# Linear attention plus a mixture of experts on one core: weights loaded in parts, tables made at one time, six sequences' attention before the expert tiles

### Which function is being tuned?

```
xn  = layernorm(x)                              # x: 16 sequences x 512 rows x 128
# linear attention, 16 heads of 8, causal
q, k = elu(xn Wq) + 1, elu(xn Wk) + 1;  v = xn Wv
att  = (causal sum of q k v) / (causal sum of q k)  @ W_out
# mixture of 32 experts, 4 chosen per row
t   = rmsnorm(xn) * norm_scale
w   = softmax(top4(t @ gate_w.T + gate_b))
ffn = sum over the 4: w * (swiglu(t @ w1 + b1) @ w2 + b2)
out = x + att + (xn + ffn)
```

### What was edited?

- The first part of x is loaded ahead of the constants, and VectorE waits for the constants after it has measured that part.
- The weights, one load of 6,176 KB before, are loaded in eight parts, one behind each of the first eight sequences' stores.
- Behind group 0 only its counts are read; the tables of both groups are made together behind group 1, with operations on both groups at once.
- `EARLY` goes from 5 to 6: one more sequence's attention runs in front of the tiles, one less behind them.
- `FINISH_ORDER` becomes `GATHER_ORDER`, and the places at which sequences are weighed and added follow.

```diff
-EARLY = 5
+EARLY = 6
-FINISH_ORDER = (0, 1, 2, 3, 4, 5, SEQS - 2, 6, 7, SEQS - 1, *range(8, SEQS - 2))
+FINISH_ORDER = GATHER_ORDER
...
         def weighed_in(p):
-            return {EARLY: (2, 3), 8: (SEQS - 2, 6), 9: (7,), 10: (SEQS - 1,)}.get(
-                p, () if p < EARLY else (p - 2,) if p < 8 else (p - 3,))
+            return {EARLY: (2, 3), 7: (4, 5), 10: (SEQS - 2,), 11: (SEQS - 1, 8)}.get(
+                p, () if p < EARLY else (p - 2,) if p < 10 else (p - 3,))
...
+            load_x(0)
             sp.dma_start(cst[:], consts).then_inc(c_loaded, 16)
...
-            for i in range(XLOADS):
-                sp.dma_start(cols(xres, i, part * L)...
+            for i in range(1, XLOADS):
+                load_x(i)
...
-            sp.dma_start(W[:], weights).then_inc(w_loaded, 16)
...
             with sp.Fori(0, GSEQ // 2) as i:
                 for u in range(2):
                     store_xc(i * 2 + u, u)
+                    part = W[:, ds(i * (2 * W_PART) + u * W_PART, W_PART)]
+                    sp.dma_start(part, weights[:, ds(i * (2 * W_PART) + u * W_PART, W_PART)]).then_inc(w_loaded, 16)
...
             def tables(g):        # tensor
                 pe.matmul(TABB[:, 0:NE], ones[:], carry[:], start=True, stop=True).then_inc(cnt_done, 1)
-                if g:
-                    for b in range(2):
-                        project_kv(0, 0, b)
-                pe.wait_ge(tab_step, (g + 1) * TAB_STEPS)
-                pe.transpose(TABB[0:1, P:2 * P], tcol[:, 6:7], ident)
-                pe.transpose(TABB[0:1, 2 * P:3 * P], tcol[:, 7:8], ident).then_inc(tabT_done, 1)
+                if g < GROUPS - 1:
+                    pe.wait_ge(cnt_read, g + 1)
+                    return
+                for b in range(2):
+                    project_kv(0, 0, b)
+                pe.wait_ge(tab_step, TAB_STEPS)
+                for k in range(2 * GROUPS):
+                    m = pe.transpose(TABB[0:1, k * P:(k + 1) * P], tcol[:, 5 + k // GROUPS, k % GROUPS:k % GROUPS + 1], ident)
+                m.then_inc(tabT_done, 1)
...
             def tables(g):        # vector
-                TT(cnt_pad, TABB[:, 0:NE], eseg, ALU.add)
-                TS(ti[:, 0, :], TABB[:, 0:NE], float(FT - 1), None, ALU.add).then_inc(tab_step, 1)
+                TT(cnt_pad[:, g, :], TABB[:, 0:NE], eseg, ALU.add)
+                TS(ti[:, 0, g, :], TABB[:, 0:NE], float(FT - 1), None, ALU.add).then_inc(cnt_read, 1)
+                dve.wait_ge(cnt_read, g + 1)
+                dve.tensor_copy(padtab[0:1, g * NE:(g + 1) * NE], cnt_pad[0:1, g, :]).then_inc(pads_ready, 1)
+                dve.memset(carry[:], 0.0).then_inc(carry_ready, 1)
+                if g < GROUPS - 1:
+                    return
...
             measure(0)
+            dve.wait_ge(c_loaded, 48)
+            dve.tensor_copy(stri[:], cst[:, C_STRI:C_STRI + P])
+            TS(gatew[:], prm[:, P_GATE:P_GATE + NE], prm[:, P_NS:P_NS + 1], None, ALU.mult).then_inc(consts_ready, 1)
             scales(0)
```

More of the change, by code:

```diff
@@ L51 @@
 OV = E + 1
+W_PART = NE * WROW // GSEQ
 SK = 2 * L
@@ L146, in build @@
         sidx = sb("sidx", [P, SEQS * TPS * TOPK], I32)
-        tf = sb("tf", [P, 8, NE])
-        ti = sb("ti", [P, 2, NE], I32)
-        tcol = sb("tcol", [P, 8])
+        tf = sb("tf", [P, 7, GROUPS, NE])
+        ti = sb("ti", [P, 2, GROUPS, NE], I32)
+        tcol = sb("tcol", [P, 7, GROUPS])
         padtab = sb("padtab", [1, GROUPS * NE], I32)
@@ L213, in build @@
         max_free, rank_step, place_step = sems("max_free rank_step place_step")
-        tab_step, cnt_done, tabT_done, pads_ready, tabs_ready, gidx_ready = sems(
-            "tab_step cnt_done tabT_done pads_ready tabs_ready gidx_ready")
+        tab_step, cnt_done, tabT_done, cnt_read, pads_ready, tabs_ready, gidx_ready = sems(
+            "tab_step cnt_done tabT_done cnt_read pads_ready tabs_ready gidx_ready")
         pads_done = [sem(f"pads_done{g}") for g in range(GROUPS)]
@@ L234, in build @@
         (fin_stored,) = sems("fin_stored")
-        LN_STEPS, TOP_STEPS, TAB_STEPS = 16, 11, 10
+        LN_STEPS, TOP_STEPS, TAB_STEPS = 16, 11, 9
         AHEAD = 2
@@ L314, in _, with load_x @@
         def _(sp):
+            part = SEQS // XLOADS
+            def load_x(i):
+                sp.dma_start(cols(xres, i, part * L).rearrange("p (t e) -> p t e", e=E),
+                             x_d[:, i * part * TPS:(i + 1) * part * TPS, :]).then_inc(x_loaded[i], 16)
+            load_x(0)
             sp.dma_start(cst[:], consts).then_inc(c_loaded, 16)
@@ L322, in _ @@
                 sp.sem_inc(y_stored[q], 16)
-            part = SEQS // XLOADS
-            for i in range(XLOADS):
-                sp.dma_start(cols(xres, i, part * L).rearrange("p (t e) -> p t e", e=E),
-                             x_d[:, i * part * TPS:(i + 1) * part * TPS, :]).then_inc(x_loaded[i], 16)
+            for i in range(1, XLOADS):
+                load_x(i)
             sp.wait_ge(fills_ready, 1)
@@ L402, in _ @@
                     sp.wait_ge(scattered[g][u], 16 * TPS * TOPK * GSEQ // 2)
-                sp.wait_ge(tabs_ready, g + 1)
+                sp.wait_ge(tabs_ready, 1)
                 for i in range(LAG):
@@ L603, in _ @@
                 if s == 0:
-                    act.wait_ge(w_loaded, 16)
+                    act.wait_ge(w_loaded, 16 * GSEQ)
                     act.wait_ge(c_loaded, 48)
@@ L609, in _ @@
             act.wait_ge(bias_ready, 1)
-            act.wait_ge(tabs_ready, GROUPS)
+            act.wait_ge(tabs_ready, 1)
             def weights_in(n, q, col):
@@ L740, in tables @@
                 pe.matmul(TABB[:, 0:NE], ones[:], carry[:], start=True, stop=True).then_inc(cnt_done, 1)
-                if g:
-                    for b in range(2):
-                        project_kv(0, 0, b)
-                pe.wait_ge(tab_step, (g + 1) * TAB_STEPS)
-                pe.transpose(TABB[0:1, P:2 * P], tcol[:, 6:7], ident)
-                pe.transpose(TABB[0:1, 2 * P:3 * P], tcol[:, 7:8], ident).then_inc(tabT_done, 1)
-                pe.wait_ge(tabs_ready, g + 1)
+                if g < GROUPS - 1:
[7 more added lines that the diff above has]
+                m.then_inc(tabT_done, 1)
+                pe.wait_ge(tabs_ready, 1)
             def project_kv(s, u, b):
@@ L930, in _ @@
                 dve.memset(vx[u][:, :, E:OV], 1.0)
-            dve.wait_ge(c_loaded, 48)
-            dve.tensor_copy(stri[:], cst[:, C_STRI:C_STRI + P])
-            TS(gatew[:], prm[:, P_GATE:P_GATE + NE], prm[:, P_NS:P_NS + 1], None, ALU.mult).then_inc(consts_ready, 1)
             dve.sem_inc(rank_read, SLOTS)
@@ L1083, in tables @@
                 last_places((g + 1) * GSEQ - 1, SLOTS - 1)
-                c = g * TAB_STEPS
-                cnt_pad, nt, tend, tstart, past, skipped, off = (tf[:, i, :] for i in (0, 1, 2, 3, 4, 5, 6 + g))
-                expert, before, used, local, inside = (tcol[:, i:i + 1] for i in range(5))
+                cnt_pad, nt, tend, tstart, past, skipped, off = (tf[:, i, :, :] for i in range(7))
+                expert, before, used, local, inside, first, col = (tcol[:, i, :] for i in range(7))
@@ new lines, in tables @@
+                dve.memset(carry[:], 0.0).then_inc(carry_ready, 1)
+                if g < GROUPS - 1:
+                    return
+                j2 = jcol.broadcast_to([P, GROUPS])
+                TS(ti[:, 1, :, :], ti[:, 0, :, :], FT.bit_length() - 1, None, ALU.logical_shift_right).then_inc(tab_step, 1)
+                dve.wait_ge(tab_step, 1)
+                dve.tensor_copy(nt, ti[:, 1, :, :]).then_inc(tab_step, 1)
+                dve.wait_ge(tab_step, 2)
+                for k in range(GROUPS):
+                    scan = dve.tensor_tensor_scan(tend[:, k, :], ones_e[:], nt[:, k, :], 0.0, ALU.mult, ALU.add)
@@ L1098, in tables @@
+                scan.then_inc(tab_step, 1)
+                dve.wait_ge(tab_step, 3)
                 TT(tstart, tend, nt, ALU.subtract)
                 TS(past, tend, jcol, None, ALU.is_le).then_inc(tab_step, 1)
-                dve.wait_ge(tab_step, c + 5)
+                dve.wait_ge(tab_step, 4)
                 TT(skipped, past, nt, ALU.mult)
@@ L1103, in tables @@
                 dve.tensor_reduce(expert, past, AX.X, ALU.add).then_inc(tab_step, 1)
-                dve.wait_ge(tab_step, c + 6)
+                dve.wait_ge(tab_step, 5)
                 dve.tensor_reduce(before, skipped, AX.X, ALU.add)
                 TS(used, expert, float(NE), None, ALU.is_lt).then_inc(tab_step, 1)
-                dve.wait_ge(tab_step, c + 7)
-                TT(local, jcol, before, ALU.subtract).then_inc(tab_step, 1)
-                dve.wait_ge(tab_step, c + 8)
+                dve.wait_ge(tab_step, 6)
+                TT(local, j2, before, ALU.subtract).then_inc(tab_step, 1)
+                dve.wait_ge(tab_step, 7)
                 STT(inside, local, float(FT), used, ALU.mult, ALU.mult)
[L1111 to L1117, removed]
```

(11 more changed lines are left out.)

### What did one profiled run look like?

How to read it: one execution, slowest core, us unless ns; L and a number is a source line. 1 busy time by engine, 2 the same in 40 slices (tenths; PEclk the granted TensorE clock), 3 DMA queues, 4 the chain that set the end, 5 groups by cost and what they waited for, 6 DMA issues and landing times.

```text
span 760.5 us, 18983 instructions
## 1 busy us (share of the span) xinstructions
PE 687.7 (90%) x5350; PEld 592.1 (78%) x5350; DVE 657.7 (86%) x1808; ACT 515.6 (68%) x1419; POOL 521.2 (69%) x516
## 2 busy tenths in 40 slices
PE   0749989889998999999999999999799999999992
PEld 0426656579897899889898889999688898989981
DVE  5778989877886899999999988988679999999995
ACT  1638858437222898989999999999765585555542
POOL 0077777777777777776706777774777777777772
PEclk9977989999999999999999999999999999999996
DMA  7833356264222667777757777777532333333222
GB/s 253 336 142 121 120 196 237 108 232 148 98 80 81 200 216 221 225 222 219 220 177 212 221 216 223 222 227 210 163 108 64 103 107 109 97 93 91 65 64 66
DMA packets 100672, 123.83 MB, mean 163 GB/s; under 512 B 16864, under 2 KB 82784, under 8 KB 100448
## 3 DMA queue, kind: packets, MB, share of 16 engines
q1 hardware_dynamic: 84192, 89.09, 36.7%
q0 software_dynamic: 16384, 33.59, 14.6%
HBM read 60.48 MB, written 62.13 MB: 161 GB/s over the span
## 4 chain that ended last, share of the span: by engine, by line
PE 51%; POOL 21%; issue 10%; DVE 8%; DMA 6%; ACT 1%; SPq 1%; DVEq 0%; POOLq 0%; ACTq 0%
POOL W L453 13%; PE ob L894 10%; PE kvb L884 10%; PE bank L887 10%; POOL xr L453 6%; PE bank L877 5%; PE bank L795 5%; DMA spill<-xc 2%; POOL routing L453 2%; PE ob L812 2%; DMA xres<-x 1%; DMA xin<-expert_rows 1%; PE bank L785 1%; PE kvb L754 1%; SPq L325 1%
## 5 line engine op out<-in xcount | busy, mean ns | idle before, releaser
L433 POOL DMA_INDIRECT expert_rows<-xr,sidx x256 | 259.9, 1015 | 120.1 <-issue 81.0
L453 POOL DMA_INDIRECT xr<-expert_out,gidx x128 | 126.9, 991 | 68.0 <-issue 38.4
L894 PEld LDWEIGHTS ob<-wslot,tiles_c 128*128 128x128 f32 x768 | 110.1, 190 | 17.2 <-DVE tiles_c L1255 3.9
L453 POOL DMA_INDIRECT W<-expert_out,gidx x96 | 101.7, 1059 | 29.2 <-issue 29.2
L894 PE MATMUL ob<-wslot,tiles_c 128*128 128x128 f32 x768 | 117.6, 276 | 0.5 <-DVE tiles_c L1255 0.5
L884 PE MATMUL kvb<-tiles_a,wslot 128*128 128x256 f32 x384 | 115.6, 383 | 0.0
L887 PE MATMUL bank<-tiles_a,wslot 128*128 128x256 f32 x384 | 114.7, 380 | 0.0
L1244 DVE TENSOR_SCALAR tiles_b<-kvb,wslot 128x256 f32<-128x256 f32 x192 | 92.6, 482 | 23.5 <-PE kvb L884 22.5
L615 ACT ACTIVATE wslot<-W 128x386 f32 x192 | 100.4, 523 | 0.3 <-issue 0.3
L1247 DVE TENSOR_SCALAR tiles_c<-bank,wslot 128x256 f32<-128x256 f32 x192 | 92.7, 483 | 0.4 <-PE bank L887 0.4
L621 ACT ACTIVATE tiles_a<-bank 128x256 f32<-128x256 f32 x192 | 73.2, 382 | 21.3 <-PE bank L887 16.3
(11 more groups left out here) (163 smaller groups left out, 1325.6 us busy)
## 6 DMA issues: line engine op xcount, KB each, us to landing
xin<-expert_rows SPq DMA_DIRECT2D x192, 128.0 KB
expert_out<-yo SPq DMA_DIRECT2D x192, 128.0 KB
expert_rows<-zeros SPq DMA_DIRECT2D x66, 128.0 KB, 18.2
spill<-xc SPq DMA_DIRECT2D x28, 256.0 KB
xc<-spill SPq DMA_DIRECT2D x28, 256.0 KB, 3.3
W<-weights SPq DMA_DIRECT2D x1, 6176.0 KB, 18.5
expert_rows<-xr,sidx POOLq DMA_INDIRECT x256
out<-xres SPq DMA_DIRECT2D x16, 256.0 KB
```

Of the source, the lines that this page charges most:

```text
L433: pool.indirect_dma_start(out=xs[g][:, :], out_offset=bass.IndirectOffsetOnAxis(ap=sidx[:, n:n + 1], axis=0), in_=xr[:, s * L + t * E:s * ...
L453: pool.indirect_dma_start(out=yg[buf][:, c * E:(c + 1) * E], out_offset=None, in_=yd[s // GSEQ][:, :], in_offset=bass.IndirectOffsetOnAxis ...
L894: m = pe.matmul(YB[q % 2][:, i * E:(i + 1) * E], hid[q % 2][:, i * P:(i + 1) * P], wslot[q][:, 2 * FF:2 * FF + E], start=True, stop=True)
```

### What were the times without the change?

| | |
|---|---|
| median of three runs | 759.74 us (759.36 to 762.21) |
| the profiled execution | 762.3 us, span 760.5 us |
| PE busy | 687.7 us (90%) |
| DVE busy | 657.7 us (86%) |
| ACT busy | 515.6 us (68%) |
| POOL busy | 521.2 us (69%) |
| chain that ended last | PE 51%, POOL 21%, issue 10%, DVE 8%, DMA 6% |

### Did it help?

Run time went up by 1.4%.

The changed kernel takes 770.33 us (median of four runs, 768.18 to 772.21) beside 759.58 us before: a ratio of 1.014 with a 95% interval of 1.0111 to 1.017. The profiled execution took 769.96 us, with a span of 767.8 us beside 760.5.

A forecast was written before the change was run, and what follows sets the result against it. The prediction took the tail's 160 back-to-back GpSimd gathers, starting at a fixed place in the expert tiles, to bound the kernel: 759.7 + 17.3 (early sequence) - 8 (routing) - 1 (gathers) = 768 us, range 763 to 771.

The forecast's parts named there:

- The end stands at a fixed distance behind the tiles: Tail: 160 gathers, 213.7 us, start after sequence 1's adds in the expert tiles; shifting the tiles' start shifts the end equally.
- One early sequence costs 17.3 us: In front of the expert tiles: one more sequence of attention, TensorE busy throughout, adds 17.3 us.
- The gathers of the tail would take 1 us less: Tail: the last gathers run closer to 1.25 us each once attention beside them has run out, minus 1 us.
- The routing stage would save about 8 us: Routing stage: x first, weights loaded in parts and group 0's tables off VectorE's chain together save about 8 us.
- x first: Routing stage: x is issued first in place of at 2.68 us, saving about 2 us.
- the joint tables: Routing stage: group 0's tables leave VectorE's chain, minus 3.4 us; tables of both groups at the end, plus 0.5.
- the weights in parts: Routing stage: the whole weight load holds back the first sequences' stores; loading in parts saves 2, perhaps 4 us.
- The way to the other side: Late stores cost routing much more, all 160 gathers reach 1.25 us (minus 13.7): about 755 us; faster by over 0.5%: 0.06.

### Why was the prediction right, and which of its terms was too large?

**The end stands at a fixed distance behind the tiles: right, and the main cause.** The kernel became slower because one more sequence's attention stands in front of the expert tiles, while the tail behind them is set by GpSimd's 160 gathers of expert rows and does not get shorter. The gathers are issued back to back, and their start is tied to the adds of sequence 1 among the tiles. From the first of them to the last it was 213.7 us before, 212.2 us after the change, 213.6 us with the sixth early sequence alone and 215.2 us with the routing changes alone. From the first tile to the first of them it was 286.2 to 288.1 us in these four traces, and from the last of them to the end 12.9 to 13.3 us. The sixth sequence pushes all of it back, and the attention saved behind the tiles turns into waits: ScalarE stood 6.8, 6.4 and 14.8 us before the last three weighings, where the kernel before had one such wait of 7.7 us. With the sixth sequence and its order of adds put alone into the kernel before, the ratio was 1.018 (1.0125 to 1.0235), 13.7 us slower (12.5 between the medians). With a quarter of those gathers left out of both kernels the changed one was 4.0 us faster (749.46 beside 753.44 us): the loss is there only as long as the gathers are the bound.

**One early sequence costs 17.3 us: right in the traces, less in the run that has it alone.** The trace of the changed kernel has 17.30 us between successive sequences. With the sixth sequence alone the kernel was 12.5 to 13.7 us slower, not the 16.3 that the forecast's 17.3 less 1 for the gathers gives. In its trace the stretch from the last table to the first tile grew by 17.4 us (107.8 in place of 90.4), but its routing stage, of unchanged code, ended 3.1 us earlier than in the profile before (152.1 beside 155.2) and the tiles up to the first gather of the tail took 1.0 us less. Whether that is chance between executions stays open.

**The gathers of the tail would take 1 us less, closer to 1.25 us each once attention has run out: near in size, the reason not shown.** It was 1.5 us (213.7 to 212.2 in the profiles). The sixth sequence put alone into the kernel before brought 0.1 us (213.6), and beside the kernel with the routing changes alone (215.2) the changed one has 3.0 us less, so 1.5 is a mean of unequal values. The issue is 1.25 us from one gather to the next where none is long (0.94 us and 0.30 us of spacing), and some rows are long, 1.16 to 2.01 us: 33 of 160 before, 27 after, 29 with the sixth sequence alone and 35 with the routing changes alone. The attention ended at 748.8 us after the change, and the last five intervals were 1.25 us each; but before the change the last five were even too, while VectorE still worked. The Trainium skill's "GPSIMD Engine Reference", section 1, says that GpSimd's SBUF interfaces are shared with VectorE and contend with its instructions of two SBUF inputs; the trace agrees in part. VectorE's products of keys and values, which read two tiles of SBUF, ran in 49% of the time of the long rows before and in 22% of the time of the others; its adds of gathered rows, which read two as well, in 13% and 16%. No run here isolates it.

**The routing stage would save about 8 us: the step that was mis-sized.** It saves 4.4 us by the start of the last table copy, the mean of three traces of the old code and three of the new; with the routing changes alone the kernel took 0.9958 of the time before, 3.2 us less (0.9938 to 0.9978; 4.3 us between the medians). Its parts, read from these traces and not run one by one: x first 1.4 us where 2 was forecast, the joint tables 2.4 net where 2.9 was, and the weights in parts 1.1 us at first and 0.6 by the end of the first group where 2 to 4 was. The forecast for the weights came from one wait of 2.12 us in the profile of before; two other executions of the same code had no wait and 1.06 us there.

**The sum.** With the measured terms it is 759.6 + 17.3 - 4.4 - 1.5 = 771.0 us, beside 770.33 measured. The forecast of 768 us with a range of 763 to 771 held it, near the upper end, because of the routing term. The sum is no closer than its terms: executions of the changed kernel alone are 4 us apart (768.18 to 772.21 us), and the profiles alone, with the kernel before at the upper end of its runs, are 7.7 us apart and not 10.75.

**The way to the other side did not come:** it needed all 160 gathers at 1.25 us, 200 us in place of 213.7. They took 212.2. It also needed the routing stage to bring more than the forecast 8 us, and it brought 4.4.

### What carries over to other kernels?

Before work is moved from a late stage to an early one, look at what the late stage waits for last: if it is a queue whose start is tied to the stage between, the moved work is paid in full in front and turns into waits behind. Where two limits end close together, relieving one of them brings little by itself. In the kernel before the last gather landed 1 us after the last attention result was added, with 4.8 us of weighing still to come: a quarter fewer gathers brought it about 1% (0.9893), and one sequence less of attention behind the tiles shortened the 213.7 us of gathers by 0.1. An idle time of 2 us in one profile is a sample, and so is a single difference between two profiles; take it as a saving only if it stands in a second trace too.

### What did the runs show of the hardware that was not expected?

The routing stage of unchanged code ended at 155.2, 152.1 and 154.0 us in three executions. They agree to 0.1 us up to the first scatter indices at 38.8 us and part at the second (49.3, 47.1, 48.2). Between the two ScalarE stood 5.50, 3.28 and 4.43 us for a spill, which in the first of them landed at 40.8 us; the whole weight load of 6,176 KB had been issued ahead of it at 20.98 us and took 18.5 us to land. TensorE's mean granted clock from 60 to 80 us was 0.87, 0.96 and 0.90 in them. In the first of them, the kernel before, that is a stretch at 0.50 (1.2 GHz) up to about 65 us, and 1.00 (2.4 GHz) from there. With the weights in eight parts the second scatter indices came at 45.7, 45.7 and 45.8 us. By these six traces the split made this point even more than it made it early.

The first early sequence took 17.98 us in four of the six traces and 16.35 us in the other two, one of the old routing code and one of the new. In all six TensorE had been nearly idle for 1 us or more shortly before (busy for 0.00 to 0.11 us of 1). In the four the granted clock then stood at 0.50 for about 3 us, while TensorE was busy; in the two it stayed at 1.00.

GpSimd's row for a gather ends long before the data is there: 0.95 us in the row, while 2.53 us pass from the last issue to the landing in the changed kernel. The Trainium skill's "Perfetto Trace Analysis", section "DMA Instruction — SWDGE (GPSIMD)", says that the profiler's end is the end of descriptor generation and not of the transfer; the trace agrees. What bounded the tail was the issue of the gathers, one behind the other with 0.30 us between the rows, and by the share of the DMA engines not the bytes: they were busy for a third of the time there (share 0.33 from 555 to 755 us). No run changed the bytes of a gather alone.
